# Scan layer: states in pairs, their products added by GpSimd, one normalisation for two

### What is the reference?

```python
xn = (x - mu) * rsqrt(var + 1e-5) * ln_g + ln_b     # a second norm, of the already normalised input
x_b, z = split(xn @ w_in, 2)                        # 256 channels each
x_b = silu(causal_conv(x_b, 4 taps) + conv_b)
B_mat, C_mat = split(x_b @ w_xproj, 2)              # 16 states each
dt = softplus(x_b @ w_dt + b_dt)
# over the 512 tokens, for 256 channels x 16 states:
h = exp(dt * A) * h + dt * B_t * x_t
y_t = sum over states of h * C_t
y = (y + D * x_b) * silu(z);  return y @ w_out + residual
```

### What was edited?

The unit order becomes (batch, channel group, two states): the two states of a *pair* follow each other (`unit`). DVE writes the two products of a pair side by side into `hc`, which holds 3 pairs; POOL adds them (`pair_up`), and PE accumulates one sum per pair, three steps later (`LAG`), so 64 accumulations stand where 128 did. `spread_c` feeds bank 6 for even and bank 7 for odd states, one per state and batch as before. POOL builds a diagonal per state and batch, 128x512, in four buffers. The gating products of the first half come after the fourth instead of the second scan of the second half, and the opening of the new sums moves from step 64 to step 68.

Ahead of the units, one pass of statistics serves both norms: the second one's variance follows from the first's, so xn and its statistics are not computed, and x + xn becomes one ACT instruction per 128 tokens inside the unit loop (`grow`, `shift`). ACT builds `spread`, half as wide, from the identity. ACT takes four copies per batch of the bf16 splitting and DVE keeps two subtractions. B is turned from the rows of the product by 16 PE transposes (`rows_b`).

```diff
+    LAG, GATE_AT, PAIRS, DIAGS = 3, 3, 3, 4
+    def unit(q):
+        g, k2, v = q // Q, q % Q // (2 * UN), q % (2 * UN)
+        return g, v // (2 * C), v // 2 % C, 2 * k2 + v % 2
...
-    link(pool.memset(spread[:], 0.0))
-    for part in range(3):
-        link(pool.affine_select(out=spread[:], in_=spread[:], compare_op=ALU.not_equal, fill=1.0, base=-2 * N * part,
-                                pattern=[[-1, 2 * N], [0, P]], channel_multiplier=1))
-    pool.wait_ge(norm.xn_ready, NT)
-    pool.tensor_tensor(k.x[:], k.x[:], k.xn[:], ALU.add).then_inc(x_ready, 1)
+    def pair_up(p):
+        pool.wait_ge(hc_ready, 2 * p + 2)
+        pool.tensor_tensor(hc[:, p % PAIRS, 0, :], hc[:, p % PAIRS, 0, :], hc[:, p % PAIRS, 1, :], ALU.add).then_inc(paired, 1)
+    def build(d):
+        g, bb, _, n = unit(d // 2 * 2 * C + d % 2)
+        if d >= DIAGS:
+            pool.wait_ge(pushed, (d // 2 - 1) * 2 * C)
+        b = g * G2 + bb
+        column = bT[:, b * TPB:(b + 1) * TPB, n].unsqueeze(2).to_broadcast([P, TPB, P])
+        pool.tensor_tensor(diag[:, d % DIAGS, :, :], bcast(k.ident[:, 0:1], (0, TPB), (1, P)), column, ALU.mult).then_inc(diag_ready, 1)
     pool.wait_ge(bT_ready, 1)
-    for m in range(UNITS // UN):
-        g, n = m // N, m % N
-        if m >= 2:
-            pool.wait_ge(pushed, (m - 1) * UN)
-        column = bT[:, g * G2 * TPB:(g + 1) * G2 * TPB, n].unsqueeze(2).to_broadcast([P, G2 * TPB, P])
-        pool.tensor_tensor(diag[:, m % 2, :, :], bcast(k.ident[:, 0:1], (0, G2 * TPB), (1, P)), column, ALU.mult).then_inc(diag_ready, 1)
+    for d in range(DIAGS):
+        build(d)
+    for blk in range(UNITS // (2 * C)):
+        pair_up(2 * blk)
+        for d in (2 * blk + DIAGS, 2 * blk + DIAGS + 1):
+            if d < UNITS // C:
+                build(d)
+        pair_up(2 * blk + 1)
...
-    norm.scalar_sqrt(act)
-    norm2.scalar_sqrt(act)
+    act.wait_ge(norm.var_ready, 1)
+    act.activation(both_std[:], both[:], ACT.Sqrt).then_inc(norm.std_ready, 1)
+    for i in range(3):
+        rows = slice(2 * N * i, 2 * N * (i + 1))
+        act.activation(spread[rows, :, :], k.ident16[rows, 2 * N * i + N:2 * N * (i + 1)].unsqueeze(2).to_broadcast([2 * N, N, P]), ACT.Copy)\
+           .then_inc(spread_ready, 1)
...
+        act.wait_ge(bc_done, b + 1)
+        act.activation(rows_b[:, b, :], k.bank[4 + b][0:2 * N, :], ACT.Copy).then_inc(rows_ready, 1)
+        act.activation(bc[:, b, :], k.bank[4 + b][0:6 * N, :], ACT.Copy).then_inc(bc_high, 1)
+        act.wait_ge(rest_ready, b + 1)
+        act.activation(bc[2 * N:4 * N, b, :], rest[2 * N:4 * N, b % 2, :], ACT.Copy)
+        act.activation(mid[4 * N:6 * N, b % 2, :], rest[4 * N:6 * N, b % 2, :], ACT.Copy).then_inc(mid_ready, 1)
...
+    act.wait_ge(shift_ready, 1)
     for q in range(UNITS):
...
+        g, bb, c, n = unit(q)
+        if UN <= q < UN + NT:
+            t = q - UN
+            act.activation(k.x[:, t, :], k.x[:, t, :], ACT.Identity, bias=shift[:, t:t + 1], scale=grow[:, t:t + 1]).then_inc(x_ready, 1)
         if q >= UN:
             act.wait_ge(scanned, q - UN + 1)
...
+        act.activation(keep[:, q % UN, :], dt_[:, c, g * G2 + bb, :], ACT.Exp, scale=A[:, c, n:n + 1]).then_inc(keep_ready, 1)
 @block.vector
...
+    dve.tensor_scalar(both[:, 0, :], norm.mv[:, :, 1], LN_EPS, None, ALU.add)
+    dve.tensor_scalar(both[:, 1, :], norm.mv[:, :, 1], 1.0 + LN_EPS, LN_EPS * LN_EPS, ALU.mult, ALU.add).then_inc(norm.var_ready, 1)
+    dve.wait_ge(norm.std_ready, 1)
+    link(dve.reciprocal(both_rstd[:], both_std[:]))
+    for t in range(NT):
+        dve.tensor_scalar(z2[:, t, :], k.x[:, t, :], norm.mv[:, t, 0:1], both_rstd[:, 1, t:t + 1],
                           ALU.subtract, ALU.mult).then_inc(z2_ready, 1)
+    dve.tensor_scalar(grow[:], both_rstd[:, 0, :], 1.0, None, ALU.add)
+    dve.scalar_tensor_tensor(shift[:], norm.mv[:, :, 0], -1.0, both_rstd[:, 0, :], ALU.mult, ALU.mult).then_inc(shift_ready, 1)
...
+        dve.wait_ge(bc_high, b + 1)
+        dve.tensor_tensor(rest[:, b % 2, :], k.bank[4 + b][0:6 * N, :], bc[:, b, :], ALU.subtract).then_inc(rest_ready, 1)
         for c in range(C):
             i = b * C + c
             dve.wait_ge(dt_done, i + 1)
             dve.wait_ge(dt_ready, i + 1)
             dve.tensor_scalar(dt_[:, c, b, :], k.bank[i % 4][:], cols[:, 1, c:c + 1], 0.0, ALU.add, ALU.max).then_inc(gated, 1)
+        dve.wait_ge(mid_ready, b + 1)
+        dve.tensor_tensor(bc[4 * N:6 * N, b, :], rest[4 * N:6 * N, b % 2, :], mid[4 * N:6 * N, b % 2, :], ALU.subtract).then_inc(bc_ready, 1)
...
+        _, _, _, n = unit(q)
+        p = q // 2
         dve.wait_ge(scanned, q + 1)
...
+        dve.wait_ge(c_done, q // (2 * C) * 2 + n % 2 + 1)
+        if p >= PAIRS:
+            dve.wait_ge(paired if n % 2 else summed, p - PAIRS + 1)
+        dve.tensor_tensor(hc[:, p % PAIRS, n % 2, :], h[:, q % UN, :], k.bank[6 + n % 2][:], ALU.mult).then_inc(hc_ready, 1)
...
-        if q % Q == 1 and q > Q:
+        if q % Q == GATE_AT and q > Q:
...
+    pe.wait_ge(rows_ready, B)
+    pe.wait_ge(rest_ready, B)
     for t in range(NT):
         b, j = t // TPB, t % TPB
...
+        last = pe.transpose(k.bank[4][:, t * 2 * N:(t + 1) * 2 * N], rows_b[:, b, j * P:(j + 1) * P], k.ident[0:2 * N, 0:2 * N])
...
+    pe.wait_ge(spread_ready, 3)
+    pe.wait_ge(bc_ready, B)
...
+        g, bb, c, n = unit(q)
+        d = q // (2 * C) * 2 + n % 2
+        pe.wait_ge(diag_ready, d + 1)
         if q >= 2:
             pe.wait_ge(scanned, q - 1)
         for j in range(TPB):
...
+            last = pe.matmul(k.bank[4 + q % 2][:, j * P:(j + 1) * P], dtxT[:, (g * G2 + bb) * TPB + j, c, :], diag[:, d % DIAGS, j, :],
                              start=True, stop=True)
         last.then_inc(pushed, 1)
...
+    def spread_c(d):
+        g, bb, _, n = unit(d // 2 * 2 * C + d % 2)
+        if d >= 2:
+            pe.wait_ge(hc_ready, (d // 2 - 1) * 2 * C + 2 * C - 2 + n % 2 + 1)
+        pe.matmul(k.bank[6 + n % 2][:], spread[:, n, :], bc[:, g * G2 + bb, :], start=True, stop=True).then_inc(c_done, 1)
+    def accumulate(p):
+        pe.wait_ge(paired, p + 1)
+        pe.matmul(k.bank[p % UN][:], k.ident[:], hc[:, p % PAIRS, 0, :], start=False, stop=False, skip_group_check=True).then_inc(summed, 1)
+    def accumulate_at(step):
+        q = step - LAG
+        if q >= 0 and q % 2:
+            accumulate(q // 2)
+    def open_sums(g):
+        if g:
+            pe.wait_ge(gated, C * B + g * UN)
+        for i in range(UN):
+            pe.matmul(k.bank[i][:], k.ident[:], xc[:, i % C, g * G2 + i // C, :], start=True, stop=False, skip_group_check=True)
     push(0)
     push(1)
...
+    for d in range(2):
+        spread_c(d)
     for q in range(UNITS):
         if q + 2 < UNITS:
             push(q + 2)
...
+        if q == 0 or q % Q == GATE_AT + 1 and q > Q:
+            open_sums(q // Q)
+        if q >= 2 * C and q % (2 * C) < 2:
+            spread_c(q // (2 * C) * 2 + q % (2 * C))
+        accumulate_at(q)
+    for step in range(UNITS, UNITS + LAG):
+        accumulate_at(step)
```

More of the change, by code:

```diff
@@ L1034, in layer_scan @@
         norm = Norm(k, tag, ctx)
-        norm2 = Norm(k, f"{tag}2", ctx)
+        both = sb("both", [P, 2, NT])
+        both_std = sb("both_std", [P, 2, NT])
+        both_rstd = sb("both_rstd", [P, 2, NT])
+        grow = sb("grow", [P, NT])
+        shift = sb("shift", [P, NT])
         win = sb("win", [D, 2 * DI])
@@ L1049, in layer_scan @@
         dtx = sb("dtx", [P, C, B, T])
[L1050 to L1053, removed]
         bc = sb("bc", [3 * 2 * N, B, T], BF16)
-        spread = sb("spread", [3 * 2 * N, 2 * N, P], BF16)
+        rest = sb("rest", [3 * 2 * N, 2, T])
+        mid = sb("mid", [3 * 2 * N, 2, T], BF16)
+        rows_b = sb("rows_b", [2 * N, B, T])
+        spread = sb("spread", [3 * 2 * N, N, P], BF16)
         keep = sb("keep", [P, B, T])
@@ L1112, in _ @@
             link = Link(act, act_order)
-            norm.scalar_sqrt(act)
-            norm2.scalar_sqrt(act)
+            act.wait_ge(norm.var_ready, 1)
[4 more added lines that the diff above has]
+                   .then_inc(spread_ready, 1)
             act.wait_ge(loaded_w, 16 * (NW + 1))
             for g in range(B):
-                act.wait_ge(norm2.turned, g + 1)
+                act.wait_ge(norm.turned, g + 1)
                 act.activation(k.xnT[:, g * T:(g + 1) * T], k.bank[g][:], ACT.Identity, bias=lngb[:, 1:2], scale=lngb[:, 0:1])\
-                   .then_inc(norm2.xnT_ready, 1)
+                   .then_inc(norm.xnT_ready, 1)
             def silu(b):
@@ L1151, in _ @@
             act.wait_ge(bT_done, 1)
-            act.activation(bT[:].rearrange("p t n -> p (t n)"), k.bank[4][:, 0:NT * N], ACT.Copy).then_inc(bT_ready, 1)
+            act.activation(bT[:], k.bank[4][:].rearrange("p (t n) -> p t n", n=2 * N)[:, :, 0:N], ACT.Copy).then_inc(bT_ready, 1)
             for b in range(B):
@@ L1165, in _ @@
             link = Link(dve, order)
```

(23 more changed lines are left out.)

50 lines of the change are left out of this document (8 added, 42 removed).

### Where does the old version spend its time?

One profiled execution on the slowest core, in us unless ns is written; L12 is line 12 of the kernel. 1 busy time (PEld: TensorE's weight loads), 2 busy tenths in 40 slices (PEclk: granted clock), 3 DMA queues, 4 the chain that ended last, 5 costly groups with the idle time before them and its releaser, 6 DMA issues. The chain is left out here.

```text
span 1880.9 us, 26577 instructions
## 1 busy us (share of the span) xinstructions
PE 1488.3 (79%) x9314; PEld 988.5 (53%) x9314; DVE 1256.1 (67%) x2885; ACT 710.2 (38%) x1184; POOL 690.0 (37%) x853
## 2 busy tenths in 40 slices
PE   3899999729974289768999997689995485469997
PEld 2332232328853268626666665567762285347775
DVE  5766666364556735688888887956668645776665
ACT  2367666512222212135333331444444311144443
POOL 3811110037610186321222221645553140445554
PEclk9699999859988589977999999789998698579999
DMA  2210100001100001100000000300000000210000
GB/s 65 76 49 18 57 2 1 24 0 34 33 10 8 16 24 33 28 1 0 1 1 1 1 1 15 73 1 1 1 1 6 1 1 1 58 29 1 1 1 23
DMA packets 39332, 32.70 MB, mean 17 GB/s; under 512 B 13856, under 2 KB 33392, under 8 KB 39216
## 3 DMA queue, kind: packets, MB, share of 16 engines
q1 hardware_dynamic: 39216, 31.21, 6.3%
HBM read 29.99 MB, written 1.21 MB: 17 GB/s over the span
## 5 line engine op out<-in xcount | busy, mean ns | idle before, releaser
L429 DVE CUSTOM_DVE_ANT_1 la_neg<-bank,la_table 128x512 f32<-128x512 f32 x256 | 165.8, 688 | 63.3 <-PE bank L520 63.3
L1647 DVE SCALAR_TENSOR_TENSOR xn<-xn,bank 128x512 f32<-128x512 f32 x144 | 99.1, 688 | 140.2 <-PE bank L1662 137.2
L1224 DVE TENSOR_TENSOR_SCAN le_h<-le_keep,bank 128x512 f32<-128x512 f32 x128 | 156.1, 1220 | 40.0 <-ACT le_keep L1161 31.3
L1305 PEld LDWEIGHTS bank<-le_diag,le_dtxT 128*128 128x128 f32 x1024 | 134.0, 191 | 61.7 <-issue 61.1
L1108 POOL TENSOR_TENSOR le_diag<-ident,le_bT 128x1024 f32<-128x1024 f32 x32 | 62.8, 1963 | 260.9 <-PE bank L1305 196.8
L1161 ACT ACTIVATE le_keep<-le_dt,le_A 128x512 f32<-128x512 f32 x128 | 92.1, 722 | 169.9 <-DVE le_h L1224 169.9
L1546 ACT ACTIVATE xn<-bank 128x512 f32<-128x512 f32 x144 | 86.1, 598 | 167.3 <-PE bank L1662 166.9
L356 ACT ACTIVATE la_probT<-bank 128x512 f32<-128x512 f32 x256 | 139.2, 599 | 25.9 <-PE bank L539 23.9
L1505 POOL TENSOR_TENSOR lf_h_low<-lf_wu,lf_h_high 128x512 fp32r<-128x512 f32 x84 | 109.3, 1302 | 90.5 <-ACT lf_h_high L1531 90.5
L1505 POOL TENSOR_TENSOR lh_h_low<-lh_wu,lh_h_high 128x512 fp32r<-128x512 f32 x84 | 109.0, 1298 | 90.7 <-ACT lh_h_high L1531 90.7
L1305 PE MATMUL bank<-le_diag,le_dtxT 128*128 128x128 f32 x1024 | 134.9, 275 | 1.0 <-DVE le_dtxT L1216 1.0
(11 more groups left out here) (599 smaller groups left out, 3743.4 us busy)
## 6 DMA issues: line engine op xcount, KB each, us to landing
la_table<-la_scratch SPq DMA_DIRECT2D x4, 1792.0 KB, 7.3
la_bias_parts<-la_scratch_parts SPq DMA_DIRECT2D x12, 248.0 KB, 6.5
lb_w1s<-in_L_ffn_w_dram SPq DMA_DIRECT2D x8, 256.0 KB, 2.8
lb_w2s<-in_L_ffn_w_dram SPq DMA_DIRECT2D x8, 256.0 KB, 3.1
ld_w1s<-in_L_ffn_w_dram SPq DMA_DIRECT2D x8, 256.0 KB, 2.8
ld_w2s<-in_L_ffn_w_dram SPq DMA_DIRECT2D x8, 256.0 KB, 3.1
out_dram<-x SPq DMA_DIRECT2D x1, 1024.0 KB, 5.1
le_win<-in_L_attn_a_w_in_dram SPq DMA_DIRECT2D x1, 256.0 KB, 2.6
```

The costliest lines, as they stand in the source:

```text
L429: dve.tensor_tensor_reduce(out=neg[:, u % 2, :].rearrange("p (c i) -> p c i", i=P), in0=k.bank[u % RING1][:].rearrange("p (c i) -> p c i", ...
L1224: dve.tensor_tensor_scan(h[:, i, :], keep[:, i, :], k.bank[4 + q % 2][:], 0.0, ALU.mult, ALU.add).then_inc(scanned, 1)
L1305: last = pe.matmul(k.bank[4 + q % 2][:, j * P:(j + 1) * P], dtxT[:, t, i % C, :], diag[:, q // UN % 2, i // C * TPB + j, :], start=True, s ...
L1647: dve.scalar_tensor_tensor(gated[:, n % 2, :], sl, 1.0 if t < ET else ALPHA, up, ALU.mult, ALU.mult).then_inc(gated_ready, 1)
```

### How long did it take before?

| what | value |
|---|---|
| time, median of 3 runs | 1883.96 us (1881.46 to 1886.21) |
| the profiled execution: its time, its span | 1882.82 us, 1880.9 us |
| DVE, PE, ACT, POOL busy, share of the span | 67%, 79%, 38%, 37% |
| L1224 scan: count, busy, idle before it | 128, 156.1 us, 40.0 us |
| L1232 weigh: count, busy, idle before it | 128, 84.6 us, 0.0 us |
| L1305 push, L1318 accumulate: PE busy | 134.9 us, 131.5 us |
| L1108 diagonals: POOL busy, idle before it | 62.8 us, 260.9 us |

### What was predicted before the run?

The unit loop was taken as bound by the chain weigh, spread_c, accumulate, push, scan between PE and DVE. Loop -34.6, norms -18.4 and B, C and dt +5.1 gave -47.9 us from 1882.82: 1835 us, range 1826 to 1849.

### What happened to the run time?

New time over old: 0.9775, so faster.

The changed kernel takes 1841.5 us (median of 4 runs, 1840.44 to 1843.16) against 1884.2 us before (4 runs): ratio 0.9775, 95% interval 0.9758 to 0.9792. Its profiled execution took 1840.44 us, with a span of 1838.7 us. The forecast was 1835 us with a range of 1826 to 1849. The time lies in the range; the cause that the prediction named for the old pace did not hold, as told further down. The gain is 42.4 us between the profiled executions instead of 47.9.

What follows compares the result with a forecast made beforehand.

Steps and rivals of the forecast that it cites:

- the cause that the prediction named for the old pace: Unit loop: PE's accumulation for each unit may not start before the weigh, and the next scan's push queues behind it.
- The norms: Layer's start to first product: one statistics pass for two norms, 18.4 us less (bounds 12.7 to 19.4).
- The copy for `spread`: Norm stage: ACT's three 32x2048 bf16 copies, taken at 1.90 us each.
- B, C and dt: Stage between convolution and first scan: more ACT copies and waits, 5.1 us more, bounds 0 and 8.
- ACT's wait for DVE's subtraction: B, C and dt stage: one wait per batch of about 0.7 us, 2.8 in all.
- The contention with GpSimd: B, C and dt stage: POOL's first builds stretch DVE's products with two SBUF operands, taken as 1.5 us.
- The loop: Unit loop, first scan to last gating: DVE sets the pace at 1.75 us a unit, 34.6 us less.
- the seam: Between the loop's halves: gating products 2.48 us on DVE and about 3.60 for PE's new opening, 6.1 together.
- GpSimd as bound: Rival, unit loop: pair_up and build make GpSimd the bound at 2.26 us a unit, 1900 us; chance 0.04.
- The clock: Rival, unit loop: TensorE falls to 1.2 GHz, 2.8 us a unit, 1969 us; chance 0.03.
- ACT's keep: Rival, unit loop: the keep releases the scan, pace stays near 2.05, 1873 us; chance 0.04.
- The small new wait: Rival, unit loop: weighs hang on POOL or PE, 0.1 to 0.15 us a unit, 1848 to 1854 us; chance 0.12.

Runs made afterwards that it cites:

- experiment 7: Kernel before, with only the spread matrix built by three ACT copies and GpSimd's memset and masks gone: 1873.48 us, ratio 0.9943.
- experiment 8: Changed kernel with GpSimd's first diagonals held until dt*x is done: 1839.72 us in a single run.
- experiment 3: Changed kernel with both spread_c of a block issued at the block's first step, ahead of the accumulation: 1835.26 us.
- Experiment 1: Kernel before, in its old unit order, with each accumulation two steps behind its weigh: 1883.52 us, ratio 1.0002.
- Experiment 2: Changed kernel without the pairs: GpSimd adds nothing, PE accumulates all 128 products, four steps behind: 1852.69 us.
- experiment 5: Changed kernel with each of GpSimd's additions done twice, the first into a tile that nobody reads: 1846.91 us.
- experiment 4: Experiment 3's kernel with the seam's gating products and openings issued one by one, two units apart, instead of in blocks of four: 1828.68 us.

### Why was the prediction right, step by step?

*The norms: 18.4 us less forecast, 18.4 measured.* From the layer's start to the first convolution step it took 32.45 us before (822.25) and takes 14.04 now:

```profile
793.38 5.75 ACT L1138 ACTIVATE le_spread<-ident 32x2048 bf16<-32x2048 bf16 x3
...
800.08 6.25 PE L1299 MATMUL bank<-xnT,le_win 128*128 128x512 f32 x14 [0.82 <-ACT xnT L1143]
...
802.57 0.55 DVE L1222 TENSOR_SCALAR le_xc<-le_xp,le_cw,le_cols 128x512 f32<-128x512 f32 x1 [4.32 <-ACT le_xp L1158]
```

The copy for `spread` has the 1.90 us of the row chosen. But a step of the reason was wrong: "POOL's removed residual add and masks ran beside this and count nothing by themselves" is refuted for the masks by experiment 7, where building `spread` on ACT in their place brings the first product 9.1 us nearer to the layer's start, about half of the 18.4. The price was right all the same, and in part by luck: the interval before was taken whole from the earlier trace rows, with DVE's stretched steps in it, and the new one was added up from rows that nothing stretched.

*B, C and dt: 5.1 us more forecast, 7.6 measured* (convolution to first scan 63.9 us before, 71.5 now). ACT's wait for DVE's subtraction was the term that was too small, 4.9 us in all instead of 2.8, since DVE first finishes the batch before:

```profile
835.07 0.63 ACT L1170 ACTIVATE le_bc<-le_rest 32x512 bf16<-32x512 f32 x1 [1.37 <-DVE le_rest L1231]
...
851.36 1.28 ACT L1179 ACT_TABLE_LOAD   x1
```

The last Exp is 11.4 us later than before as counted from the convolution (9.7 forecast). The contention with GpSimd cost 1.6 us on the two products (1.5 taken; experiment 8). Another 0.6 us came behind them, from the start of PE's turn of dt*x to the first scan (8.5 instead of 8.0 us). The Trainium skill, page SBUF — State Buffer, section Who interferes with whom, says that a DVE instruction with two SBUF inputs contends with a GpSimd instruction that reads SBUF, and that one with at most one SBUF input does not, outside DVE's 2-port modes, which it says tensor_scalar can enter. The trace agrees: L1242 and L1243, with two SBUF inputs, were stretched, and L1258 and L1267, with one, were not. L120 of the kernel before, a tensor_scalar whose only tensor from SBUF is x, was stretched beside the masks (10.80 instead of 4.19 us); in which mode it ran no run shows. So one SBUF input alone is no sign that an instruction is safe beside GpSimd.

*The loop: 34.6 us less forecast, 30.6 measured.* Its terms: scan 3 starts 6.93 us after the first scan (6.9 forecast); the end takes 4.95 (5.3); the seam cost 7.6 (12.95 us for three units less 3 x 1.77) instead of 6.1, most of that for the openings at the lower clock (4.90 instead of 3.60); the pace is 1.77 a unit instead of 1.75. Of the 4.0 us that the loop lacks, the pace makes about 2.5 and the seam 1.5. The near agreement of the pace hides two errors: undisturbed, scans follow after 1.71 us, and one wait of 0.24 us in four units was overlooked. The prediction checked the push for lateness and not spread_c (experiment 3).

*What failed in the argument* is the cause named for the old pace: "PE does an accumulation for each unit and may not start it before the weigh". Experiment 1 takes just that wait away and gains nothing. The chain weigh, spread_c, accumulate, push, scan was the right one, but its first link is spread_c, which needs a bank of C that the weigh just ended has read. In the new order spread_c, issued at step q, waits for weigh(q - 2) and no longer for weigh(q). The prediction has spread_c in the old chain, but credits the gain to the accumulation alone and does not ask what spread_c waits for in the new order; where its wait stayed as it was (experiment 1), the lag gained nothing. Experiment 2 gains 17.6 us with order and lag together. That the pairing of states was needed for this is not shown: in the old order, too, a refilled bank is wanted only by weigh(q + 3), and spread_c issued a step later there was not run.

*The rivals.* GpSimd as bound: fell; in experiment 5 even 7.15 us of GpSimd for four units left the scans at 1.77 us. The clock: at 1.00 in all of the loop but the seam; after PE had idled 3.30 us in one piece it was lower, for one block of openings. The clock that swings with short idles, which the Trainium skill reports on the page TensorE: Matmul & The Clock Gate, section A second HAM failure mode: psum-queue depth-cycling, did not show in this loop. A clock that swings would also have cost less than the rival's 1969 us, which has the lower level throughout. ACT's keep: fell, no scan of the changed loop idles for it. The small new wait was there, 0.06 us a unit, on PE and not on GpSimd.

### What carries over to other kernels?

When two instructions of one queue wait for the same event, taking away the wait of one gains nothing while the other still waits ahead of the work behind them (experiment 1); write down for each instruction ahead in the queue what it waits for, not only how long it runs. A block of four that one engine does at a seam idles the next engine in one piece and then delays it in one piece; in single steps between the regular work it cost 6 us less here (experiment 4). Before work is moved to an engine with a low busy share, look at the stage: ACT, 38% busy over the span before, was the bound in the stage that it was given more of.

### What did the runs show of the hardware?

Beside GpSimd's masks a 128x16 step of DVE took 3.79 instead of 0.18 us, and 16 normalising steps of 128x128 took 10.80 instead of 4.19 us. After 3.30 us without a matmul the granted clock was 0.58 from 1000 to 1004 us, and a push took 1.55 instead of 1.05 us. Half a diagonal of 512 columns took GpSimd 1.05 us alone, and 2.06 for two in a row, against 1.91 for one of 1024 columns.
